# Attention sums of a masked GAT layer: read from PSUM by VectorE, with the masked factor's difference formed by TensorE

## What was changed

VectorE adds the sums up itself, taking its operands from PSUM; nothing is copied out and GpSimd has no part in it. After the first chunk of the next sweep is made, it takes banks 0 to 3, then 4 to 7 (six instructions for each half); TensorE's next sweep waits for a half. Four more instructions, over all banks, stand after chunks 4, 6, 8 and 10. The factor of the second table is made negative (`-WEIGHT`), so that `hmat` subtracts; the mask's matmuls take a table with the sign turned back (`plus`, made once for each pair of heads, 4224 f16 elements in a partition) and accumulate into the same columns of PSUM. ScalarE's ELU part moves from the end of a sweep to chunk 14, VectorE's to chunk 18. `MIXED = 16` gives the chunks the same split as before.

```diff
-                    for n, t in enumerate((bexp, dexp)):
+                    for n, (t, weight_of) in enumerate(((bexp, WEIGHT), (dexp, -WEIGHT))):
                         vec.wait_ge(exp_out, n + 1)
-                        nc.vector.tensor_scalar(t[:], t[:], WEIGHT, None, ALU.mult).then_inc(weighted, 1)
+                        nc.vector.tensor_scalar(t[:], t[:], weight_of, None, ALU.mult).then_inc(weighted, 1)
...
-        own = h2t[:, 0:GB * CO].rearrange("p (b e) -> p b e", b=GB)
-        own_h = own[:, :, 0:2 * CH].rearrange("p b (k e) -> p b k e", k=2)
-        own_n = own[:, :, 2 * CH:CO].rearrange("p b (k e) -> p b k e", k=2)
+        sums_ps = psum[:].rearrange("p (b e) -> p b e", b=GB)[:, :, 0:2 * CH].rearrange("p b (k e) -> p b k e", k=2)
+        plus1 = sb("plus1", [P, NC, 2, CD], F16, scope)
+        plus = [h2t[:, 0:NC * CD].bitcast(F16).rearrange("p (c k e) -> p c k e", c=NC, k=2), plus1[:]]
         o = spare[:, 2 * IW:2 * IW + GB * F].rearrange("p (b f) -> p b f", b=GB)
         neg = spare[:, 2 * IW + GB * F:2 * IW + 2 * GB * F].rearrange("p (b f) -> p b f", b=GB)
         bsum = sb("bsum", [P, GB, 2, C1], F32, scope)
-        dsum = sb("dsum", [P, GB, 2, CD], F32, scope)
+        low = sb("low", [P, GB, 2, C1], F32, scope)
...
+        MIXED = 16
+        mixed_to = [c * MIXED // NC for c in range(NC + 1)]
+
         def both_by_act(c):
-            return c % 2 == 0
+            return mixed_to[c + 1] == mixed_to[c]
 
         def made(s, c):
 
-            return s * (NC + NC // 2) + c + 1 + (c + 1) // 2
-
-        def stepped(s, c, k):
-
-            return s * (NC + NC // 2) + 3 * (c // 2) + (k + 1 if both_by_act(c) else 3)
+            return s * (NC + MIXED) + c + 1 + mixed_to[c + 1]
+
+        def stepped(s, c):
+
+            return s * (2 * NC - MIXED) + 2 * (c + 1) - mixed_to[c + 1]
...
-        def sums(ops, link, g, a):
-            heads = slice(2 * a, 2 * a + 2)
-            low = dsum[:, :, :, 0:C1]
-            for k in range(2):
-                link(ops.tensor_scalar(bsum[:, :, k, :], own_h[:, :, k, 2 * C1:CB], 1.0 / THIRD, None, ALU.mult))
-            link(ops.tensor_tensor(bsum[:], bsum[:], own_h[:, :, :, C1:2 * C1], ALU.add))
-            link(ops.tensor_tensor(dsum[:], own_n, own_h[:, :, :, CB:CH], ALU.subtract))
-            link(ops.tensor_tensor(bsum[:], bsum[:], own_h[:, :, :, 0:C1], ALU.add))
-            link(ops.tensor_tensor(low, low, dsum[:, :, :, C1:CD], ALU.add))
-            link(ops.tensor_tensor(low, low, blocks_of(ratio, g)[:, :, heads].unsqueeze(3).to_broadcast([P, GB, 2, C1]), ALU.mult))
-            link(ops.tensor_tensor(bsum[:], bsum[:], mean[:, heads, :].unsqueeze(1).to_broadcast([P, GB, 2, C1]), ALU.add))
-            link(ops.tensor_tensor(bsum[:], bsum[:], low, ALU.add))
-
-        def quotients(ops, link, a):
-            link(ops.tensor_tensor(o[:, :, 2 * a * D:2 * (a + 1) * D].rearrange("p b (k d) -> p b k d", k=2), bsum[:, :, :, 0:D],
-                                   inv[:].unsqueeze(3).to_broadcast([P, GB, 2, D]), ALU.mult))
-
-        def clear_bank(copy, b):
-            return copy(own[:, b, :], banks[b][:, 0:CO])
+        HALF = GB // 2
+        TAKEN = 6
+        PARTS = 2 * TAKEN + 4
...
+                        if c == 0 and s < NP:
+                            pe.wait_ge(plus_ready, s + 1)
                         m = hmat[(NC * s + c) % NHB]
                         for b in range(GB):
-                            if c == 0 and s > 0:
-                                pe.wait_ge(cleared[b % 2], (GB // 2) * (s - 1) + b // 2 + 1)
+                            if c == 0 and s > 0 and b % HALF == 0:
+                                pe.wait_ge(summed, PARTS * (s - 1) + TAKEN * (b // HALF + 1))
                             for k in range(2):
                                 nc.tensor.matmul(banks[b][:, k * CH:(k + 1) * CH], m[:, k, b * P:(b + 1) * P],
                                                  vals[:, c, 2 * a + k, :], start=(c == 0 and k == 0), stop=(c == NC - 1),
                                                  skip_group_check=True)
-                            last = nc.tensor.matmul(banks[b][:, 2 * CH:CO], mask[:, c, b * P:(b + 1) * P],
-                                                    vals[:, c, 2 * a:2 * a + 2, CB:CH], start=False, stop=(c == NC - 1),
-                                                    skip_group_check=True)
+                            last = nc.tensor.matmul(sums_ps[:, b, :, CB:CH], mask[:, c, b * P:(b + 1) * P],
+                                                    plus[a][:, c], start=False, stop=(c == NC - 1), skip_group_check=True)
...
-                def clear(s):
-                    act.wait_ge(fin_free, s + 1)
-                    for b in range(0, GB, 2):
-                        act.wait_ge(swept, GB * s + b + 1)
-                        clear_bank(nc.scalar.copy, b).then_inc(cleared[0], 1)
-
                 def negative_exp(g):
-                    act.wait_ge(quotient_ready, NP * (g + 1))
+                    act.wait_ge(summed, PARTS * NP * (g + 1))
...
-                        if c == 2 and s > 0:
-                            clear(s - 1)
-                    if s % NP == 0 and s > 0:
-                        negative_exp(s // NP - 1)
-                clear(NSW - 1)
...
-                def clear(s):
-                    vec.wait_ge(fin_free, s + 1)
-                    for b in range(1, GB, 2):
-                        vec.wait_ge(swept, GB * s + b + 1)
-                        clear_bank(nc.vector.tensor_copy, b).then_inc(cleared[1], 1)
-
-                def invert(s):
-                    vec.wait_ge(den_ready, s + 1)
-                    nc.vector.reciprocal(inv[:], bsum[:, :, :, D]).then_inc(inv_ready, 1)
+                def positive(a):
+
+                    nc.vector.tensor_scalar(plus[a], vals[:, :, 2 * a:2 * a + 2, CB:CH], -1.0, None, ALU.mult
+                                            ).then_inc(plus_ready, 1)
+
+                def take(s, half):
+
+                    a, r = s % NP, slice(half * HALF, (half + 1) * HALF)
+                    before = PARTS * s + TAKEN * half
+                    vec.wait_ge(swept, GB * s + HALF * (half + 1))
+                    if before > 0:
+                        vec.wait_ge(summed, before)
+                    for k in range(2):
+                        typical = mean[:, 2 * a + k, :].unsqueeze(1).to_broadcast([P, HALF, C1])
+                        nc.vector.scalar_tensor_tensor(bsum[:, r, k, :], sums_ps[:, r, k, 2 * C1:CB], 1.0 / THIRD, typical,
+                                                       ALU.mult, ALU.add).then_inc(summed, 1)
+                    nc.vector.tensor_copy(low[:, r], sums_ps[:, r, :, CB + C1:CH]).then_inc(summed, 1)
+                    vec.wait_ge(summed, before + 2)
+                    nc.vector.tensor_tensor(bsum[:, r], bsum[:, r], sums_ps[:, r, :, C1:2 * C1], ALU.add).then_inc(summed, 1)
+                    vec.wait_ge(summed, before + 3)
+                    nc.vector.tensor_tensor(low[:, r], low[:, r], sums_ps[:, r, :, CB:CB + C1], ALU.add).then_inc(summed, 1)
+                    vec.wait_ge(summed, before + 4)
+                    nc.vector.tensor_tensor(bsum[:, r], bsum[:, r], sums_ps[:, r, :, 0:C1], ALU.add).then_inc(summed, 1)
+
+                def add_up(s, n):
+
+                    g, a = s // NP, s % NP
+                    heads = slice(2 * a, 2 * a + 2)
+                    vec.wait_ge(summed, PARTS * s + 2 * TAKEN + n)
+                    if n == 0:
+                        ins = nc.vector.tensor_tensor(low[:], low[:], blocks_of(ratio, g)[:, :, heads].unsqueeze(3).to_broadcast(
+                            [P, GB, 2, C1]), ALU.mult)
+                    elif n == 1:
+                        ins = nc.vector.tensor_tensor(bsum[:], bsum[:], low[:], ALU.add)
+                    elif n == 2:
+                        ins = nc.vector.reciprocal(inv[:], bsum[:, :, :, D])
+                    else:
+                        if a == 0 and g > 0:
+                            vec.wait_ge(o_out, 16 * g)
+                        ins = nc.vector.tensor_tensor(
+                            o[:, :, 2 * a * D:2 * (a + 1) * D].rearrange("p b (k d) -> p b k d", k=2), bsum[:, :, :, 0:D],
+                            inv[:].unsqueeze(3).to_broadcast([P, GB, 2, D]), ALU.mult)
+                    ins.then_inc(summed, 1)
...
+                positive(0)
                 for s in range(NSW):
                     for c in range(NC):
                         make(s, c)
-                        if c == 6 and s > NP and s % NP == 1:
-                            output(s // NP - 1)
-                        if c == 1 and s > 0:
-                            clear(s - 1)
-                        if c == 22 and s > 0:
-                            invert(s - 1)
-
-                count = [0]
-
-                def link(ins):
-                    count[0] += 1
-                    ins.then_inc(last_sums, 1)
```

(71 more changed lines are left out.)

## What the kernel has to compute

```python
# N = 4096 nodes, F = 128, H = 4 heads of D = 32, adj is N x N with a share of 1/256 ones
h = jnp.maximum(_layernorm(x), 0.0)
x = x + masked_max_over_neighbours(h, adj)          # first stage, untouched here
h = jnp.maximum(_layernorm(x), 0.0)
Wh = (h @ W).reshape(N, H, D)
e = s_src[:, None, :] + s_dst[None, :, :]           # s = einsum(Wh, a) per head
e = jnp.where(e >= 0, e, 0.2 * e)
e = jnp.where(adj[:, :, None] > 0, e, -9e15)
att = softmax(e, axis=1)
x = x + elu(einsum('ijh,jhd->ihd', att, Wh))
```

## Where the time went without the edit

| what | value |
|---|---|
| time, median of 3 | 1334.22 us |
| profiled execution, its own time | 1334.57 us |
| its span in the trace | 1332.9 us |
| busy over the span: PE, DVE, ACT, POOL | 1145.4, 1170.1, 864.4, 200.4 us |
| mean of one: L1219, L1222, L1225 on DVE | 1308, 1453 (1406 from `srow`), 883 ns |
| DVE copies of banks, L1118 | 32, 18.2 us |
| ACT copies of banks, L1118 | 32, 15.0 us |
| mean granted TensorE clock | 0.956 of full speed |

### Profiler output for the unedited kernel

How to read it: one execution, slowest core, us unless ns; L and a number is a source line. 1 busy time by engine, 2 the same in 40 slices (tenths; PEclk the granted TensorE clock), 3 DMA queues, 4 the chain that set the end, 5 groups by cost and what they waited for, 6 DMA issues and landing times. The chain is left out here.

```text
span 1332.9 us, 24944 instructions
## 1 busy us (share of the span) xinstructions
PE 1145.4 (86%) x9291; PEld 741.4 (56%) x9291; DVE 1170.1 (88%) x1397; ACT 864.4 (65%) x1126; POOL 200.4 (15%) x129
## 2 busy tenths in 40 slices
PE   3899999999899999899996382989897989799793
PEld 0344444444344444344442252989897989799793
DVE  5999989989889898698895569999999999999995
ACT  4766566655466565366531156979897989788792
POOL 3920000000000000000000012050505042332500
PEclk9999999999999999899999686999998999899987
DMA  8645455444345454344300043014203410440000
GB/s 272 223 138 175 128 161 170 129 158 134 124 155 175 128 174 144 111 127 159 96 33 2 2 180 138 2 47 176 97 1 112 153 71 1 169 164 2 12 7 17
DMA packets 36999, 148.90 MB, mean 112 GB/s; under 512 B 6645, under 2 KB 11381, under 8 KB 30709
## 3 DMA queue, kind: packets, MB, share of 16 engines
q1 hardware_dynamic: 36856, 147.02, 32.7%
HBM read 111.22 MB, written 35.72 MB: 110 GB/s over the span
## 5 line engine op out<-in xcount | busy, mean ns | idle before, releaser
L1153 PE MATMUL psum<-vals,hmat 128*128 128x165 f16 x4096 | 436.2, 239 | 72.6 <-DVE hmat L1225 41.2
L1156 PE MATMUL psum<-vals,mask 128*128 128x132 f16 x2048 | 427.3, 223 | 0.0
L1153 PEld LDWEIGHTS psum<-vals,hmat 128*128 128x128 f16 x4096 | 322.7, 98 | 79.8 <-DVE hmat L1225 49.3
L560 DVE TENSOR_TENSOR acc<-psum,acc 128x1024 f32<-128x1024 f32 x256 | 313.1, 1223 | 48.7 <-PE psum L319 36.6
L319 PE MATMUL psum<-pick,hparts 128*128 128x512 f16 x1024 | 265.8, 382 | 0.3 <-DVE pick L541 0.2
L256 ACT CAST rest_code<-psum 128x512 f16<-128x512 f32 x256 | 151.2, 591 | 160.8 <-PE psum L338 160.8
L350 PE MATMUL psum<-rest_pick,hparts 128*128 128x512 f16 x1024 | 251.4, 379 | 4.4 <-DVE acc L569 4.4
L248 ACT CAST code<-psum 128x512 f16<-128x512 f32 x256 | 150.3, 587 | 135.6 <-PE psum L304 126.7
L1176 ACT ACTIVATE step<-wh,dbig 128x1024 bf16<-128x1024 f32 x192 | 203.4, 1138 | 37.2 <-DVE hmat L1225 36.4
L1176 ACT ACTIVATE step<-srow,dbig 128x1024 bf16<-128x1024 f32 x192 | 202.5, 1139 | 25.7 <-DVE hmat L1225 19.7
L1156 PEld LDWEIGHTS psum<-vals,mask 128*128 128x128 f16 x2048 | 205.7, 100 | 0.0
(11 more groups left out here) (153 smaller groups left out, 960.5 us busy)
## 6 DMA issues: line engine op xcount, KB each, us to landing
adjs<-in_adj_t SPq DMA_DIRECT2D x128, 512.0 KB, 3.8
mask_t_dram<-mask_t SPq DMA_DIRECT2D x32, 1024.0 KB, 6.7
mask<-mask_t_dram SPq DMA_DIRECT2D x16, 2048.0 KB, 8.4
srow<-s_dram SPq DMA_DIRECT2D x4, 1024.0 KB, 6.0
wh<-s_dram SPq DMA_DIRECT2D x4, 1024.0 KB, 10.6
out_x<-wh SPq DMA_DIRECT2D x4, 512.0 KB, 3.3
last_row<-rest_code SPq DMA_DIRECT2D x64, 1.0 KB, 2.2
xs<-in_x SPq DMA_DIRECT2D x1, 256.0 KB, 3.0
```

What stands on the lines that cost most here:

```text
L560: nc.vector.tensor_tensor(acc_of(u), near_ps[s % 2], acc_of(u), ALU.max).then_inc(maxed, 1)
L1153: nc.tensor.matmul(banks[b][:, k * CH:(k + 1) * CH], m[:, k, b * P:(b + 1) * P], vals[:, c, 2 * a + k, :], start=(c == 0 and k == 0), stop ...
L1156: last = nc.tensor.matmul(banks[b][:, 2 * CH:CO], mask[:, c, b * P:(b + 1) * P], vals[:, c, 2 * a:2 * a + 2, CB:CH], start=False, stop=(c ...
```

## On the chip

New time over old: 0.9765, so faster.

The changed kernel takes 1301.97 us (median of 4 runs, 1301.32 to 1304.31) against 1334.2 us: a ratio of 0.9765, 95% interval 0.9752 to 0.9777. It is 32.2 us faster; 19 us were forecast.

The account below looks back on a forecast made before the run. VectorE would need 55.1 us a sweep, TensorE pacing most of it: 51.8 + 4.1 + 1.2 + 2.5 = 59.6 us, 2.7 less, 19 us in seven; tail 3 less, tables 3 more: 1315 us, range 1302 to 1329.

Parts of the forecast that it names:

- TensorE alone needs 51.8 us a sweep: Attention sweep: TensorE's own time for 768 matmuls, from 445 matmuls in 30 us at full clock, is 51.8 us.
- the 3.5 us that the forecast put down to a lowered clock before the change: Old attention sweep of 62.3 us: 3.5 us left beside TensorE's 51.8 and 7.0 idle, laid to lowered clock after stalls.
- VectorE paces the sweep because GpSimd slows it: Old attention sweep: GpSimd's sums slow VectorE's `hmat` instructions by 8 to 30%; two chunks take 2.94 us with GpSimd idle.
- The taking costs 4.5 us: Boundary between sweeps: VectorE reads the sums from PSUM in about 4.5 us, leaving TensorE 4.1 us idle.
- The adding up: After the boundary: 2.4 us of VectorE work; VectorE takes 14.2 us against TensorE's 13.0, costing about 1.2 more.
- The lowered clock costs 2.5 us a sweep: Changed attention sweep: 2.5 us added to TensorE's time for the clock, within the forecast sweep of 59.6 us.
- The ELU stood only in VectorE's sum: Attention sweep: 1.2 us for the ELU counted in VectorE's 55.1 us.
- The tail gains 3 us: Tail: it loses the copies and halves its sums, 3 us less.
- The two tables cost 3 us: The two `plus` tables: making them costs 3 us.
- The way to the other side: Sweep boundaries: sharp stalls drop TensorE's clock so long that a sweep takes 63 us, total 1340 us; chance of slower 0.11.

## Afterwards

### Why the kernel got faster, and where the forecast fell short

The main cause is that VectorE no longer works beside GpSimd. In the kernel before, GpSimd was busy 19.2 us in every sweep of 61.8 us (200.4 us less the 66.1 us that stay after the change, in seven sweeps), and VectorE's instructions on the 0/1 matrices took 463.5 us in all; after the change the same instructions take 407.4 us. VectorE paced the sweep, so this came off the time. Three runs show it. With the evictions (the copies of the banks to SBUF) and all waits kept, and seven of the nine instructions of GpSimd's sums left out, the kernel took 1277.9 us (one run) against 1335.02. With the evictions kept and all the sums moved from GpSimd to VectorE, it took 1306.16 us: 57 us are won by freeing VectorE of most of GpSimd's work, and about 28 go back for sums on VectorE. With the changed kernel left as it is and GpSimd given similar sums on data of its own, which nobody waits for, it took 1355.35 us in place of 1301.97.

Reading PSUM directly, which the change is named for, gave almost nothing in the sweeps when taken together with the negated table and the ELU's new place. Seven sweeps took 405.1 us in the changed kernel and 404.95 us with the old copies, VectorE's sums out of them, no negated table and the ELU where it was; no run parts the ELU's place from the rest. In the tail, where nothing else hides the work, the changed kernel is 3.4 us shorter (18.4 against 21.8 us). Without the negated table the direct reading would even be a poor choice: with the difference formed by VectorE from PSUM the kernel took 1317.04 us, more than the 1306.16 us with copies. The taking (VectorE's reading of a finished sweep's sums out of the eight banks) holds TensorE's next sweep. In that run it lasted 1.6 us longer; TensorE's waits at the first boundary grew from 2.9 to 3.7 us, its clock fell behind them, and the mean sweep took 1.9 us more. The sums out of SBUF can be spread behind the chunks.

The forecast, point by point:

- TensorE alone needs 51.8 us a sweep. It was busy for 52.9 of 55.9 us in the sweeps without the ELU, and for 52.6 us with most of GpSimd's sums left out, both at a granted clock of 1.00. The term was about 1 us short, and so the 3.5 us that the forecast put down to a lowered clock before the change were too many by as much.
- VectorE paces the sweep because GpSimd slows it, and two chunks take 2.94 us undisturbed. This held: after the change two chunks start 2.93 to 2.94 us apart wherever VectorE has no wait.
- The taking costs 4.5 us, so TensorE idles 4.1 us at a boundary between two sweeps. The first taking lasted 3.72 us, with 2.9 us of TensorE idle (1.23 + 0.89 + 0.80). The term was mis-sized because I added up durations of 0.42 us, while such instructions start 0.34 us apart. The Trainium skill, "VectorE: DVE Perf Modes", section "The TRN2 errata — SBUF-src ops pay a fixed extra latency per instruction", gives 120 cycles and one for each element with a PSUM source: an estimate of 400 ns for 264 elements at its 0.96 GHz, near the 423 ns of the trace; the overlap between neighbours comes off that.
- The adding up (VectorE's four further instructions of a sweep, behind later chunks) costs TensorE 1.2 us more. It cost nothing in a sweep without the ELU: TensorE idles 3.0 of 56.0 us there, all of it at the boundary. VectorE was not ahead when it left the boundary, as TensorE waits 0.80 us for its second chunk there, but it made the next ones just in time: from 884.67 to 911 us, with all the adding up in it, TensorE is busy for 26.25 of 26.33 us.
- The lowered clock costs 2.5 us a sweep. This step failed as it was argued. In the four sweeps without the ELU the granted clock is 1.00, and they take 55.9 us where 59.6 were forecast: 2.5 less for the clock, 2.3 less for the two waits above, 1.1 more for TensorE's own time. I had carried the loss over from the kernel before, whose stalls were longer (up to 6.1 us at a time, with a clock of 0.92 over the sweep from 997.9 to 1060 us), to one whose waits are 1.2 us or less at a boundary.
- The ELU stood only in VectorE's sum (1.2 us a sweep), not in TensorE's. The three sweeps with it take 60.5 us. In the first of them TensorE idles 5.5 us, 2.5 more, and is busy 2.0 us more at a clock of 0.97. VectorE waits 1.48 us for ScalarE, which does its two passes (2.1 us) ahead of a step, and then does 2.4 us of its own; TensorE waits 2.06 us behind that, and its clock is 0.76 from 975 to 980 us. So a lowered clock there was, but from a stall that the forecast did not have. This miss went the other way and hid part of the others, which is luck: had all seven sweeps taken 55.9 us, the kernel would have taken about 1288 us (an estimate, 1302 less three times 4.6). The mean is 57.9 us, 3.9 less than before where 2.7 were forecast: 27.2 us in seven sweeps, not 19.
- The tail gains 3 us: 4.0 measured. The two tables cost 3 us: they take 1.3 us each, and the first taking stands at 879.01 us, 0.75 us later than the first copy did, and 1.9 us later than in the run without the tables (877.13).
- The way to the other side was a stall at each boundary that drops TensorE's clock for long. It came at one boundary of seven, from 1170.7 to 1176.7 us at a clock of 0.71 to 0.72, in a sweep that took no longer than the others of its kind (60.47 us). How near it was at the rest, a longer taking shows: with one 1.6 us longer the waits of 2.02 and 1.69 us were followed by six microseconds at 0.50, which is 1.2 GHz. The time, 1301.97 us, lies at the very edge of the range from 1302: the way and the reason held, and the size was 13 us off.

### What to carry to other kernels

Before moving work off VectorE to an idle GpSimd, look at the mean of VectorE's instructions inside and outside GpSimd's busy time: here about 6 us of sums a sweep, done by VectorE, beat 19 us of them on GpSimd by 29 us in 1335. What reads a result straight from PSUM is charged to whoever wants the bank back; do it if the taking is short, and move all work that can wait behind the next chunks. And do not carry the clock's loss over from a kernel with other waits: 2.5 us a sweep were set down, and the clock was 1.00 in four sweeps of seven and below it (0.94 to 0.97) in three, for another reason. A small lengthening of the wait for the banks can cost most through the clock: of the 13.4 us lost in seven sweeps by a taking 1.6 us longer, 10.2 lay in slower matmuls.

### What the runs showed of the hardware

How hard GpSimd slowed VectorE hung on GpSimd's instruction. VectorE's and GpSimd's timelines of the kernel before, from 1000 us (start, length, line), VectorE first:

```profile
1001.25 1.43 DVE L1222 SCALAR_TENSOR_TENSOR hmat<-wh,ndcol,mask 128x1024 f16<-128x1024 f32 x1
1002.60 0.89 DVE L1225 TENSOR_TENSOR hmat<-step,mask 128x1024 f16<-128x1024 bf16 x1
...
1006.62 2.73 DVE L1225 TENSOR_TENSOR hmat<-step,mask 128x1024 f16<-128x1024 bf16 x1
```

```profile
1000.36 3.06 POOL L1104 TENSOR_SCALAR bsum<-acc 128x264 f32<-128x264 f32 x2 [19.67 <-DVE acc L1118]
...
1005.69 3.11 POOL L1106 TENSOR_TENSOR dsum<-acc 128x1056 f32<-128x1056 f32 x1
```

Beside GpSimd's scaling, which has one tensor input, L1225 (VectorE's minimum of two tensors, 1024 elements) takes 0.89 us where it takes 0.68 alone. It ends at 1003.49, 0.07 us behind the scalings, so most of it ran beside them. Beside the subtraction of two tensors (L1106) it takes 2.73 us: it ends at 1009.35, 0.55 us behind the end of GpSimd's instruction at 1008.80, as if it had stood still until then. The Trainium skill, "SBUF — State Buffer", section "SBUF: two separate sides", has VectorE and GpSimd share a pair of ports as a lock that is held for a whole instruction, also where VectorE's instruction has two SBUF inputs and GpSimd's reads SBUF. Beside GpSimd's instruction on two tensors the trace agrees (2.73 us). Beside its one-input scaling it does not, by the ends as they are recorded: had L1225 waited for the scaling's end at 1003.42, it could not have ended 0.07 us later, and the measurement decides. The run that left most of GpSimd's sums out has both cases, beside the scaling and beside the quotient of two tensors:

```profile
883.93 0.89 DVE L1225 TENSOR_TENSOR hmat<-step,mask 128x1024 f16<-128x1024 bf16 x1
...
914.62 1.54 DVE L1225 TENSOR_TENSOR hmat<-step,mask 128x1024 f16<-128x1024 bf16 x1
```

Most of what its mean (740 ns) lies above the 683 ns with GpSimd idle comes from the quotient: seven times 0.86 us, against seven times 0.21 for the scaling.

TensorE's granted clock stood at 1.00 through six boundaries of the changed kernel with three waits (at the first 1.23, 0.89 and 0.80 us). At the remaining one, with 1.22 and 0.89 us, it fell to 0.71 over the stretch from 1170.7 to 1173.7 us, so such waits did not always leave it up. In the run without the negated table it went to 0.50 (1.2 GHz) behind waits of 2.02 and 1.69 us at the first boundary. There were 12 matmuls between the first two waits in both; from 885 to 888 us 26 matmuls were recorded there and 47 in the changed kernel.
